# Matmuls on zeros in TensorE's waits at the borders of a four-stage kernel

## The edit

A helper issues matmuls of 512 bf16 columns on a tile of zeros, whose results nobody reads. They are placed in TensorE's program before and in the norm waits of the triangle's end (behind its signals), behind the last projection of the graph stage, and before four passes of the Fourier stage. The tile is the one that the first stage already cleared for such matmuls of its own, now held for the whole program and passed to each stage. No other engine's program changes.

```diff
@@ -34,6 +34,12 @@
 def shifted(ap, offset, dims):
 
     return bass.AP(ap.tensor, ap.offset + offset, [list(ap.ap[0])] + [list(d) for d in dims])
+
+
+def idle_columns(pe, ps, bank, zeros, count):
+
+    for _ in range(count):
+        pe.matmul(ps[:, bank, :], zeros[:, 0:P], zeros[:, :], start=True, stop=True)
 
 
 def wait_for(engine, signal, value):
...
@@ -765,6 +770,7 @@
                     if u == SUMS_AT[1]:
                         sums_over_j(p, 1)
 
+            idle_columns(pe, ps, 0, zeros, 5)
             pe.wait_ge(half_done, 2 * HH)
             pe.wait_ge(woz_made, 1 + GR)
             for n in range(4):
...
@@ -782,6 +788,13 @@
                     mm = pe.transpose(ps[0:TT, 2 + n, (t - GT * n) * C:(t - GT * n + 1) * C], yT[0:C, t * TT:(t + 1) * TT], ident[0:C, 0:C])
                 mm.then_inc(y_mm, 1)
 
+            idle_columns(pe, ps, 0, zeros, 8)
+            for n in range(2):
+                pe.wait_ge(squared, n + 1)
+                idle_columns(pe, ps, 0, zeros, 6)
+            pe.wait_ge(rstd_ready, 1)
+            idle_columns(pe, ps, 0, zeros, 12)
+
             def turn_h(c):
                 if c % FT_HALF == 0:
                     pe.wait_ge(h_ready, c // FT_HALF + 1)
...
@@ -811,6 +824,13 @@
                     for t in range(GT * n, GT * n + GT):
                         mm = pe.matmul(ps[0:TT, 2 + n, (t - GT * n) * C:(t - GT * n + 1) * C], hid[:, t * TT:(t + 1) * TT], w2[:, :], start=True, stop=True)
                     mm.then_inc(f_mm, 1)
+            idle_columns(pe, ps, 0, zeros, 8)
+            pe.wait_ge(rstd_ready, 3)
+            idle_columns(pe, ps, 0, zeros, 8)
+            pe.wait_ge(squared, 4)
+            idle_columns(pe, ps, 0, zeros, 10)
+            pe.wait_ge(rstd_ready, 4)
+            idle_columns(pe, ps, 0, zeros, 14)
 
         def scaled_copy(engine, e, dst, src, scale):
             return engine.activation(dst, src, ACT.Copy, scale=scale) if e == "act" else engine.tensor_scalar(dst, src, scale, None, ALU.mult)
...
@@ -1485,6 +1505,10 @@
                     turn(L, k, j)
                 wait(xT_out, xt_base(L, k) + NT_)
                 projected(k, L).then_inc(last_mm, 1)
+            idle_columns(pe, ps, GATHER_BANK, zeros, 8)
+            for n in range(2):
+                wait(rstd_ready, LK + n + 1)
+                idle_columns(pe, ps, GATHER_BANK, zeros, 10)
 
         @block.scalar
         def _(act):
...
@@ -1931,6 +1955,11 @@
                         pe.wait_ge(out_by[e], copied(e, job - BANKS + 1))
                 return ps[:, job % BANKS, :]
 
+            def idle(name, count):
+
+                bank(name, 0)
+                idle_columns(pe, ps, FIRST[name] % BANKS, zeros, count)
+
             def done(name):
                 for e in ("act", "dve"):
                     if copied(e, FIRST[name] + dict(STAGE)[name]):
...
@@ -1955,12 +1984,14 @@
                 mm.then_inc(mm_done, 1)
 
             for name, before, src, w in (("dense1", "along_h", S[:, :, :].rearrange("p a b -> p (a b)"), wd[0]), ("dense2", "dense1", S1[:, :], wd[1])):
+                idle(name, 2)
                 done(before)
                 for j in range(2):
                     cols = slice(HALF[0] * j, HALF[0] * j + HALF[j])
                     pe.matmul(bank(name, j)[:, 0:HALF[j]], w[:, :], src[:, cols], start=True, stop=True).then_inc(mm_done, 1)
 
 
+            idle("turn", 6)
             pe.wait_ge(shrunk, 2)
             for j in range(dict(STAGE)["turn"]):
                 at = bank("turn", j)
...
@@ -1981,6 +2012,7 @@
                 mm.then_inc(mm_done, 1)
 
 
+            idle("back_w", 16)
             done("back_h")
             for j in range(LAST):
                 at = bank("back_w", j)
...
@@ -2092,6 +2124,7 @@
         nodes = buffer("nodes", [P, 2 * C * H // 2])
         tri, *tri_later = triangle_constants(nc, ctx, signals, a, nodes[:, :])
         gat, gat_later = graph_constants(nc, ctx, signals, a, ident[:, :])
+        zeros = ctx.enter_context(nc.sbuf_tensor("zeros", [P, 512], BF16))
         fft, fft_later = fourier_constants(nc, ctx, signals, a)
         rows = tokens[:, 0:H // 2, :]
```

More of the change, by code:

```diff
@@ L58, in load_rows, with nonlocal_stage @@
     queue.dma_start(dst[ROW + W:2 * ROW, NT - 1:NT, :], pixel(0, 0, ROW - W, 1)).then_inc(rest, 16)
-def nonlocal_stage(nc, signals, x, w_both, w_g, w_out, identity, ident, tokens, later):
+def nonlocal_stage(nc, signals, x, w_both, w_g, w_out, identity, ident, tokens, warm, later):
     D = w_both.shape[2]
@@ L147, in nonlocal_stage @@
         probs, added, ones = sb("probs", [P, PROBS, NQ]), sb("added", [P, 2, NQ]), sb("ones", [P, 2, D])
-        warm = sb("warm", [P, 512], BF16)
         y, ysum = sb("y", [P, 2, PER * 2, ROW]), sb("ysum", [P, 2, PER * 2, ROW])
@@ L470, in _, with triangle_stage @@
                     pool.tensor_tensor(to, probs[:, tile_of(c, 0) % PROBS, :] if m == 1 else to, probs[:, tile_of(c, m) % PROBS, :], ALU.add).then_inc(adds_done, 1)
-def triangle_stage(nc, signals, tokens, turned_or_nodes, k):
+def triangle_stage(nc, signals, tokens, turned_or_nodes, zeros, k):
     HEADS, DK = 8, 8
@@ L1191, in triangle_constants, with graph_stage @@
     return k, load, clear, make
-def graph_stage(nc, signals, nodes, tokens, ident, k_):
+def graph_stage(nc, signals, nodes, tokens, ident, zeros, k_):
     L = 4
@@ L1863, in fourier_constants, with fourier_stage @@
     return k, later
-def fourier_stage(nc, signals, x, ident, k, out):
+def fourier_stage(nc, signals, x, ident, zeros, k, out):
     LAMBDA = 0.01
@@ L2107, in later @@
             return each(loads), each(clears), each(makes)
[L2109 to L2112, removed]
+        nonlocal_stage(nc, signals, a["x"], a["nonlocal_w_both"], a["nonlocal_w_g"], a["nonlocal_w_out"], a["identity"], ident, rows, zeros, later)
+        triangle_stage(nc, signals, rows, nodes[:, :], zeros, {**tri, "ident": ident})
+        graph_stage(nc, signals, nodes[:, :], rows, ident, zeros, gat)
+        fourier_stage(nc, signals, tokens, ident, zeros, fft, out)
 def laid_out(inputs):
```

## The computation

```python
# 1 non-local attention over the 3136 pixels
f = softmax(theta(x) @ phi(x).T); x = x + (f @ g(x)) @ w_out + b_out
# 2 triangle attention, 8 heads, then two layer norms round a dense block
att = softmax(einsum("bijhd,bjlhd->bijlh", q, k) / sqrt(dk), axis=2)
out = einsum("bijlh,bijhd,bjlhd->bilhd", att, v1, v2)
h = layer_norm(x + out @ Wo)
x = layer_norm(relu(h @ W1 + b1) @ W2 + b2 + h)
# 3 four graph-attention layers, a projection of all five states, a layer norm
y = concatenate([x, x1, x2, x3, x4], -1); x = layer_norm(y @ proj_w.T + proj_b)
# 4 Fourier layer: rfft2, two dense layers by blocks, soft shrink, irfft2, + x
x = irfft2(shrink(dense2(relu(dense1(rfft2(x)))))) + x
```

## Baseline

| what | value |
|---|---|
| time, median of 3 runs | 809.38 us (807.58 to 809.42) |
| the profiled execution's own time | 809.56 us |
| its span, slowest core (core 6) | 807.0 us |
| spans of the 8 cores | 802.4 to 807.0 us |
| mean granted TensorE clock, core 6 | 0.885 |
| PE, DVE, ACT, POOL busy | 646.8, 492.2, 336.8, 255.7 us |

### One profiled run, no edit

How to read it: one execution, slowest core, us unless ns; L and a number is a source line. 1 busy time by engine, 2 the same in 40 slices (tenths; PEclk the granted TensorE clock), 3 DMA queues, 4 the chain that set the end, 5 groups by cost and what they waited for, 6 DMA issues and landing times. The chain is left out here.

```text
span 807.0 us, 16549 instructions; the slowest of 8 cores (802.4 to 807.0 us)
## 1 busy us (share of the span) xinstructions
PE 646.8 (80%) x7036; PEld 377.2 (47%) x7037; DVE 492.2 (61%) x739; ACT 336.8 (42%) x666; POOL 255.7 (32%) x178
## 2 busy tenths in 40 slices
PE   8999999999988887999774745967775877695484
PEld 4533433333337566766632533533443544365462
DVE  3836666766386677899948453465373375365525
ACT  3235444444545348566412415246315126512123
POOL 5066676577662003899820010020020020000200
PEclk9969999999997899999996958889887789899667
DMA  3300000000000000000000000000000000000001
GB/s 72 72 1 2 1 1 2 1 1 2 1 1 1 2 2 2 2 3 3 3 2 0 1 1 1 1 1 1 1 1 1 1 1 1 1 1 1 2 1 41
DMA packets 13620, 4.73 MB, mean 6 GB/s; under 512 B 11693, under 2 KB 13549, under 8 KB 13549
## 3 DMA queue, kind: packets, MB, share of 16 engines
q1 hardware_dynamic: 12973, 3.41, 1.9%
q10 hardware_dynamic: 576, 0.28, 0.2%
HBM read 2.89 MB, written 0.80 MB: 5 GB/s over the span
## 5 line engine op out<-in xcount | busy, mean ns | idle before, releaser
L404 DVE TENSOR_REDUCE nl_part<-nl_banks 112x1 f32<-112x448 f32 x196 | 111.6, 618 | 66.4 <-PE nl_banks L213 65.5
L470 POOL TENSOR_TENSOR nl_added<-nl_added,nl_probs 128x448 f32<-128x448 f32 x112 | 127.2, 1136 | 46.0 <-DVE nl_nmax_cols L418 26.0
L375 ACT ACTIVATE nl_probs<-nl_banks 128x448 f32<-128x448 f32 (+1 forms) x175 | 85.7, 541 | 90.8 <-PE nl_banks L265 90.8
L213 PE MATMUL nl_banks<-nl_phi,nl_theta 32*112 32x448 f32 x392 | 115.4, 590 | 1.7 <-DVE nl_part L404 1.7
L256 PE MATMUL nl_banks<-nl_theta,nl_phi 32*128 32x448 f32 x350 | 92.9, 589 | 0.0
L981 POOL TENSOR_TENSOR nodes<-tri_area,tri_v2s 128x1792 f32<-128x1792 f32 x20 | 79.9, 4032 | 15.5 <-ACT tri_area L819 8.9
L981 DVE TENSOR_TENSOR tri_area<-tri_area,tri_banks 128x1792 f32<-128x1792 f32 x36 | 71.1, 2013 | 3.8 <-ACT tri_banks L885 2.1
L1594 POOL TENSOR_TENSOR gat_sq<-tokens 128x896 f32<-128x896 f32 x3 | 5.0, 1680 | 164.1 <-DVE tokens L1687 164.1
L1349 PE MATMUL gat_banks<-gat_gather,nodes 64*64 64x49 f32 (+1 forms) x896 | 29.8, 288 | 27.6 <-PEq L528 14.1
L213 PEld LDWEIGHTS nl_banks<-nl_phi,nl_theta 32*112 32x112 f32 x392 | 37.3, 174 | 25.6 <-DVE nl_part L404 18.5
L256 PEld LDWEIGHTS nl_banks<-nl_theta,nl_phi 32*128 32x128 f32 x350 | 30.9, 190 | 37.8 <-ACT nl_probs L375 30.2
(11 more groups left out here) (251 smaller groups left out, 1173.5 us busy)
## 6 DMA issues: line engine op xcount, KB each, us to landing
out_dram<-fft_Y SPq DMA_DIRECT2D x8, 98.0 KB
gat_wvp<-in_graph_wvp_dram SPq DMA_DIRECT2D x2, 192.0 KB
nl_x_in<-in_x_dram SPq DMA_DIRECT2D x1, 320.0 KB
nl_x_in<-in_x_dram SPq DMA_DIRECT2D x1, 304.0 KB
nl_x_in<-in_x_dram SPq DMA_DIRECT2D x2, 128.0 KB, 4.6
gat_wqk<-in_graph_wqk_dram SPq DMA_DIRECT2D x1, 256.0 KB
fft_tab<-in_dft_dram SPq DMA_DIRECT2D x1, 146.0 KB, 2.1
nl_w_both<-in_nonlocal_w_both_dram ACTq DMA_DIRECT2D x1, 128.0 KB, 4.2
```

The costliest lines, as they stand in the source:

```text
L213: mm = pe.matmul(bank[0:TT, 0:NQ], projected[THETA][r:r + D, q:q + TT], projected[PHI][r:r + D, kc * NQ:(kc + 1) * NQ], start=True, stop=True)
L375: act.activation(probs[0:KT[m], i % PROBS, :], ps[0:KT[m], S_BANKS[i % 4], 0:NQ], ACT.Exp).then_inc(probs_ready, 1)
L404: dve.tensor_reduce(part[:, t, kc:kc + 1], ps[0:TT, BANK[n], 0:NQ], AX.X, ALU.max).then_inc(dve_out, 1)
L470: pool.tensor_tensor(to, probs[:, tile_of(c, 0) % PROBS, :] if m == 1 else to, probs[:, tile_of(c, m) % PROBS, :], ALU.add).then_inc(adds_ ...
```

## A guess before measuring

The prediction took a serial chain of norm steps and TensorE bursts, slowed to 1.2 GHz after waits, as the bound. Gains of 1.6 + 2.5 + 1.4 + 1.2 + 1.8 = 8.5 us, taken as 7 off 809.4, gave 802.4 us (798.5 to 806.5).

## Measured

Run time went down by 1.1%.

The changed kernel takes 799.6 us (median of four runs, 797.84 to 802.05) against 809.4 us before. The ratio is 0.9887 with a 95% interval of 0.9862 to 0.9912, so 1.1% faster. The forecast was 802.4 us, between 798.5 and 806.5.

The account below looks back on a forecast made before the run.

Parts of the forecast that it names:

- Output projection: Border before the output projection, which ran at clock 0.57 for some 3 us: 1.4 us to gain.
- dense block: From the first turning of h to the second dense layer: first half 7.59 us, second 6.01, so 1.6 us.
- last Fourier pass: Last pass of 6.06 us: half would go, but VectorE's four additions of 1.1 us then bind, so 1.8 us.
- empty for about 12 us: Where the change acts, TensorE stands still about 12 us at a time and the clock falls to 1.2 GHz.
- Graph's first product: Graph stage: product 3.22 against 1.91 us, 80 gathers 2.38 against 1.38; with the smaller ones 2.5 us.
- At the high clock all blocks fit in their waits: At the high clock, every block of matmuls on zeros was to end within the wait it fills.
- The way to slower that the prediction named: Zeros fail to hold the clock: 14 at triangle's end overrun 1.8 us, others add 2; 813 us, slower 0.04.
- Price of a matmul on zeros: Estimated from the last transform: 0.43 us each at the low clock, 0.22 at the high.
- First Fourier pass: 9.69 us for 256 matmuls, about 7.4 at high clock; norm-signal gap stays empty, so 1.2 of 2.3 us.
- Dense layers: no net gain: The dense layers were put at no net gain in the sum.
- 8.5 us summed: Sum of the forecast gains: 1.6 + 2.5 + 1.4 + 1.2 + 1.8 us.
- The 1.5 us taken off the sum for lost clocks: Some waits will lose the clock all the same, so 7 us was forecast instead of the summed 8.5.

## Review

### Why the prediction was right, and where its terms were wrong

The direction, the mechanism and the range were right: 799.6 us lie within 798.5 to 806.5, and 9.8 us were gained where 7 were forecast. The main cause is the granted clock. With the 131 matmuls on zeros cut from 512 columns to 16, all other things the same, the kernel took 809.55 us against 809.82, the clock stood at 0.50 in the norm wait again and the turning of h behind it took 1.92 us instead of 1.04. With full columns the bursts behind the waits ran at 0.99 to 1.00 on the slowest core. The Trainium skill, page "TensorE: Matmul & The Clock Gate", section "What's actually happening", says that "the default state is throttled, and activity releases the throttle"; this trace agrees, with 0.50 in the empty waits before and 1.00 at the same bursts after.

Point by point, on the slowest cores of the two profiles:

- Output projection, dense block, last Fourier pass. Forecast were 1.4, 1.6 and 1.8 us; measured 1.5, 1.6 and 1.7. Only the 1.6 was read from the same work at both clocks. The 1.4 came from a stretch of 3 us at 0.57, and the 1.8 from halving the pass until VectorE's four additions bind; after the change these did run without a gap, 4.11 us from 789.60.
- The waits were said to be empty for about 12 us. They were 11.88, 14.08 and 15.03 us, but only 5.29 before the last pass, and in the 18 us before the output projection TensorE had waited no longer than 2.2 us at a time and still ran at 0.57.
- Graph's first product, forecast 2.5 us. By its end the gathers and the product had gained 2.7 us, but on this core the clock fell once more in the next wait, where nothing was placed (0.71 from 480 to 483 us): two matmuls of 512 columns there took 1.92 us at 481.74 where they took 1.02 before, and by the scores 1.1 us of the 2.7 were left. The step that failed is the assumption that what is gained in a burst is kept to the next stage. On most cores it was more than kept: from the product to the scores seven cores took 12.2 to 12.3 us before, and six took 9.8 to 9.9 after.
- "At the high clock all blocks fit in their waits" was the step that failed at the triangle's end. Behind empty gaps of 2.05 and 2.26 us the clock was down while the matmuls on zeros ran, and 18 of them took 5.75 us and 14 took 4.88. They ended 0.5 and 0.9 us behind VectorE and cost 0.3 and 0.9 us. With more matmuls in the two gaps the 14 took 3.19 us and the border was 0.9 us shorter, though the whole (798.7 us) can't be told from 799.6. The way to slower that the prediction named, matmuls on zeros that fail to hold the clock and outlast their waits, was thus partly there, at 1.2 us of the 3.8 that it put on it.
- Price of a matmul on zeros, estimated at 0.22 us at the high clock. Eight of them take 1.89 us from the first start to the last end; less the 0.379 that the last one takes that is 0.216 each. The Trainium skill, page "TensorE: Matmul & The Clock Gate", section "Wait — 56ns, not 53.3ns?", gives 215.7 ns for 512 columns back to back at the high clock; this trace agrees.
- First Fourier pass: forecast 1.2 us because the gap of 5.2 us between the last two norm signals stays empty. The clock did fall there (0.51 from 748 to 751 us), but the ten matmuls behind it brought it back before the pass, which ran at 1.00: 2.1 us. With the 28 matmuls behind the graph taken out the pass took 9.69 us again.
- "Dense layers: no net gain" was wrong by 2.3 us, the largest miss: a term put at nothing, though the clock table showed TensorE at 0.50 in these layers. They take 4.03 us instead of 7.02, less 0.7 that comes back in the shrink, where VectorE had begun on the first half while the slower matmuls still ran. Without their ten matmuls they took 7.0 us on five of eight cores. On six cores of the kernel before they took only 5.5 us, so the miss is smaller there.

That the sum came near is in part luck, since the misses offset each other: 8.5 us summed, 2.3 and 0.9 more in the Fourier stage, 1.2 less for outlasted waits, 1.4 less at the graph's first product, and 0.5 more in the graph's rest and small differences give the 9.6 us of the two profiles. The 1.5 us taken off the sum for lost clocks were about what the two outlasted waits cost, and the Fourier stage gave more than that back.

The sum was made for one core, and the metric is the slowest. The median core gained 14 to 17 us: on the six faster cores the output projection gained 2.7 us instead of 1.5, the way from the graph's first product to the scores 2.4 where the slowest core lost 0.3, and the rest of the graph, where nothing was placed, was 3 us shorter. The slowest cores gained 9.6: before and after they come some 6 us late out of the first 406 us, where nothing was changed and their granted clock was 0.75 from 25 to 50 us against 0.80 to 0.93 on the cores that come earlier, and they don't get the shorter graph. In that rest of the graph TensorE was busy 187.7 us on the slowest core and 185.1 on the fastest with the same instructions. With the triangle's matmuls alone the kernel took 806.3 us, with the later ones alone 805.6, though single cores of the first were down to 789.7. Why the clock stays low for longer on some cores in the first stage is open.

### What to carry to other kernels

Where TensorE's bursts follow waits on other engines, compare a burst with a twin of the same work at the other granted clock: in the dense block that gave 1.6 us, and 1.6 were measured. The gain of a burst can still be lost in the next wait, as 1.6 of 2.7 us were in the graph. Matmuls on zeros behind an empty gap can run at the low clock and outlast their wait (4.88 us for 14 instead of 3.19), so look whether the last one ends before the work that TensorE waits for. Take the sum on the core that sets the metric, and treat gains on other cores as not yet earned.

### What was not expected of the hardware

- Matmuls on zeros with 512 columns held or brought back the clock (0.99 to 1.00 at the bursts behind, 799.6 us); the same 131 with 16 columns, each with its full weight load, did not (0.50 in the wait, 809.55 us).
- A stretch where nothing was placed took different times with the same instructions: the rest of the graph stage 248.8 to 253.1 us over the cores of these kernels. After the change it was 252.1 us on the two late cores and 248.8 to 249.4 on the others.
- Cores with the same program reached the output projection between 404 and 415 us over all these kernels, with and without the matmuls on zeros; the 15 that came at 411.6 us or later are those whose granted clock was below 1.00 (0.90 to 0.94) from 50 to 75 us.
